# Scatters of an expert stage moved and spaced by memsets, in a fused attention and mixture-of-experts kernel

### What is the reference?

```python
x = x + attention(layernorm(x))          # x: 8 batches x 512 tokens x 128, 16 heads, causal, float32
x = x + moe(layernorm(x))                # 8 experts, 128 -> 512 -> 128
# moe:
logits = x_flat @ gate_w.T
probs = softmax(logits)
topk_probs, topk_idx = top_k(probs, 2)
hidden = relu(einsum('th,ehf->tef', x_flat, w1) + b1)
all_out = einsum('tef,efh->teh', hidden, w2) + b2
y = sum(take(all_out, topk_idx) * topk_probs)
```

### Which lines change?

- Batch 6: VectorE finishes its reciprocal roots and normalises its rows in group 2 of the last batch, before the first table of slots, instead of in group 3. All eight of its scatters follow the last step of attention on GpSimd.
- Batch 7: its eight scatters stand two to a slot in slots 15 to 18.
- A memset of 288 columns of a buffer that is no longer needed (`pause`) stands on GpSimd ahead of each scatter of batch 6, behind each scatter of batch 7, and behind each store of a result but the last.
- The ring of results has 16 places, not 8.
- The row numbers (`place`) are reduced straight into int32, by a maximum, without the separate conversion.

```diff
--- before.py
+++ after.py
@@ -61,14 +61,15 @@
 ROUNDS0 = (0, (SLOTS[0] - DIGITS) // ROUND + 1)
 ROUNDS = -(-NSLOTS // ROUND)
 TABLE = ROUNDS * ROUND + DIGITS - ROUND
-Y_RING = 8
+Y_RING = 16
+PAUSE = 288
+SET_STEPS = 11
 
 TAIL = dict(heads=0, norm=0, sorted6=1, attention=1, copy_attention=1, project=2, add=2, keep=4, best=4, second=5,
             count=8, stats=8, positions=9, place=10, moments=11, roots=12, normalise=15, blocks=15, lists=16, past=18, experts=19,
             slots=22, pack=25, scale=27, exps=28, weights=29)
 
-SCATTERS6 = {slot: 1 + number for number, slot in enumerate(range(1, 14, 2))}
-SCATTERS = {slot: number for number, slot in enumerate((15, 17, 18, 20, 21, 23, 24, 25))}
+SCATTERS = {slot: (2 * n, 2 * n + 1) for n, slot in enumerate((15, 16, 17, 18))}
 CLEARS = {16 + e: (e,) for e in range(E)}
 
 SUMS = {slot: 2 + slot % 2 for slot in range(SLOT_ENDS[0] + 4, SLOT_ENDS[1] + 4)} \
@@ -231,7 +232,6 @@
         oh = sb("oh", [P, TOPK, CH, E])
         rest, rt, pos = (sb(n, [P, CH, E]) for n in ("rest", "rt", "pos"))
         prod = sb("prod", [P, TOPK, CH, E])
-        dstf = sb("dstf", [P, TOPK, CH])
         picks = sb("picks", [P, CH, E], BF16)
         place = sb("place", [P, BATCH, TOPK, CH], I32)
         wgt = sb("wgt", [P, TOPK, TILES])
@@ -630,6 +630,14 @@
                     out=xs_dram, out_offset=bass.IndirectOffsetOnAxis(ap=place[:, b, k, c:c + 1], axis=0),
                     in_=xn2[:, b * CH + c, :], in_offset=None).then_inc(scattered[late_batch(b)], 16)
 
+            pauses = [0]
+
+            def pause():
+
+                pool.wait_ge(const_step, SET_STEPS + pauses[0])
+                pool.memset(Ks[:, 0, 0, 0:PAUSE], 0.0).then_inc(const_step, 1)
+                pauses[0] += 1
+
             def weigh_over(s):
 
                 pool.wait_ge(pv_done, s)
@@ -681,7 +689,9 @@
                 if g == 3 and b + AHEAD_QKV < BATCH:
                     score_x(b + AHEAD_QKV)
                 if last and g == 3:
-                    scatter(b - 1, 0)
+                    for number in range(CH * TOPK):
+                        pause()
+                        scatter(b - 1, number)
 
             third_k(0)
             pool.wait_ge(const_step, 10)
@@ -710,10 +720,11 @@
 
             for i in range(NSLOTS):
                 store_y(i)
-                if i in SCATTERS6:
-                    scatter(BATCH - 2, SCATTERS6[i])
-                if i in SCATTERS:
-                    scatter(BATCH - 1, SCATTERS[i])
+                if i < NSLOTS - 1:
+                    pause()
+                for number in SCATTERS.get(i, ()):
+                    scatter(BATCH - 1, number)
+                    pause()
 
 
         @block.scalar
@@ -1505,11 +1516,8 @@
                     dve.tensor_tensor(prod[:, :, :, :], oh[:, :, :, :],
                                       pos[:, :, :].unsqueeze(1).to_broadcast([P, TOPK, CH, E]), ALU.mult).then_inc(place_step, 1)
                 if part == 1:
-                    dve.wait_ge(place_step, b * 2 + 1)
-                    dve.tensor_reduce(dstf[:, :, :], prod[:, :, :, :], AX_X, ALU.add).then_inc(place_step, 1)
-                if part == 2:
-                    dve.wait_ge(place_step, b * 2 + 2)
-                    dve.tensor_copy(place[:, b, :, :], dstf[:, :, :]).then_inc(placed, 1)
+                    dve.wait_ge(place_step, b + 1)
+                    dve.tensor_reduce(place[:, b, :, :], prod[:, :, :, :], AX_X, ALU.max).then_inc(placed, 1)
 
             def blocks_of(rows, n):
 
@@ -1675,11 +1683,16 @@
                     if g == 2 and last:
                         if a == 1:
                             choose(b - 1)
+                        if a == 5:
+                            for n in range(9):
+                                refine_roots(b - 1, n // 3, n % 3)
+                            offset_roots(b - 1)
                         if a == 6:
                             positions(b - 1, psO)
-                            for part in range(3):
+                            for part in range(2):
                                 place_rows(b - 1, part)
-
+                            for c in range(CH):
+                                normalise(b - 1, c)
                         if a == 7:
                             for part in range(4):
                                 known_blocks(part)
@@ -1694,12 +1707,6 @@
                             first_slots(part)
                         pack_experts(0, 0)
                         pack_experts(0, 1)
-                    if g == 3 and last and a == 6:
-                        for n in range(9):
-                            refine_roots(b - 1, n // 3, n % 3)
-                        offset_roots(b - 1)
-                        for c in range(CH):
-                            normalise(b - 1, c)
                     if g == 2 and not first and not last:
                         if a == 0:
                             batch_moments(b - 1)
@@ -1719,7 +1726,7 @@
                         if a == 9:
                             positions(b - 1, psO)
                     if g == 0 and b >= 2:
-                        if a < 3:
+                        if a < 2:
                             place_rows(b - 2, a)
                         if a in (3, 4, 6):
                             refine_roots(b - 2, 2, (3, 4, 6).index(a))
```

### What does the profiler show before the change?

One profiled execution on the slowest core, in us unless ns is written; L12 is line 12 of the kernel. 1 busy time (PEld: TensorE's weight loads), 2 busy tenths in 40 slices (PEclk: granted clock), 3 DMA queues, 4 the chain that ended last, 5 costly groups with the idle time before them and its releaser, 6 DMA issues.

```text
span 526.9 us, 14330 instructions
## 1 busy us (share of the span) xinstructions
PE 468.9 (89%) x4121; PEld 330.4 (63%) x4121; DVE 416.6 (79%) x1519; ACT 358.0 (68%) x782; POOL 286.2 (54%) x579
## 2 busy tenths in 40 slices
PE   3898999999999999999999999989787789999981
PEld 1644646656545555555565556459677689998971
DVE  6888888998998999899898898875656555557865
ACT  7476777767767876876877858875546457776750
POOL 5513454454666766666667665725555555545532
PEclk9859999999999999999999999999999899999997
DMA  7324233133233233233233325812122222225553
GB/s 226 127 85 132 70 101 105 52 105 100 71 110 114 73 102 115 79 100 111 85 99 117 92 81 172 232 46 64 52 71 78 82 67 74 70 83 176 178 171 101
DMA packets 49453, 54.92 MB, mean 104 GB/s; under 512 B 6563, under 2 KB 41553, under 8 KB 49376
## 3 DMA queue, kind: packets, MB, share of 16 engines
q1 hardware_dynamic: 44736, 45.18, 29.6%
q0 software_dynamic: 4320, 8.47, 4.8%
q10 hardware_dynamic: 320, 0.36, 0.2%
HBM read 34.96 MB, written 17.90 MB: 100 GB/s over the span
## 4 chain that ended last, share of the span: by engine, by line
PE 54%; DVE 26%; ACT 6%; issue 6%; another core or an unknown queue 4%; DMA 3%; POOL 1%; ACTq 1%; POOLq 0%; SPq 0%; DVEq 0%
PE psO L1046 11%; DVE psS L1360 9%; PE psS L1009 8%; PE psT L1208 7%; DVE maxs L1363 6%; PE psM L1219 5%; PE psO L1219 5%; PE psT L1022 4%; PE psS L1208 2%; ACT PT L822 2%; PE psS L1198 2%; PE psS L1012 1%; DVE xn L1289 1%; DVE maxs L1360 1%
## 5 line engine op out<-in xcount | busy, mean ns | idle before, releaser
L822 ACT ACTIVATE PT<-psT 128x512 f32<-128x512 f32 x320 | 172.4, 597 | 70.7 <-PE psO L1046 45.8
L1360 DVE CUSTOM_DVE_ANT_0 psS<-mask_row,psS 128x512 f32<-128x512 bf16 (+1 forms) x232 | 142.8, 624 | 27.5 <-PE psS L1009 27.3
L1009 PE MATMUL psS<-Ks,Qs 96*128 96x128 bf16 (+3 forms) x512 | 134.2, 310 | 11.4 <-DVE maxs L1363 6.4
L598 POOL TENSOR_SCALAR_AFFINE_SELECT PT<-PT 128x512 f32<-128x512 f32 x124 | 76.7, 633 | 70.2 <-ACT PT L822 68.4
L706 POOL DMA_INDIRECT token_y<-Qs,y_row x71 | 70.9, 998 | 75.9 <-DVE Qs L1761 41.8
L1022 PE MATMUL psT<-Qs,Ks 108*128 108x384 bf16 (+3 forms) x512 | 109.0, 299 | 2.8 <-ACT PT L822 2.1
L1009 PEld LDWEIGHTS psS<-Ks,Qs 96*128 96x128 bf16 x512 | 50.6, 99 | 56.3 <-DVE maxs L1363 25.4
L629 POOL DMA_INDIRECT sorted_x<-xn,place x64 | 63.2, 987 | 30.8 <-issue 11.3
L1363 DVE TENSOR_REDUCE maxs<-psS 128x2 f32<-128x512 f32 (+3 forms) x120 | 76.2, 671 | 3.3 <-PE psS L1012 2.6
L1046 PE MATMUL psO<-PT,Vs 128*32 128x512 f32 (+3 forms) x1024 | 75.8, 436 | 0.5 <-ACT PT L822 0.5
L1022 PEld LDWEIGHTS psT<-Qs,Ks 108*128 108x128 bf16 x512 | 44.0, 97 | 30.0 <-ACT PT L822 9.9
(11 more groups left out here) (260 smaller groups left out, 749.8 us busy)
## 6 DMA issues: line engine op xcount, KB each, us to landing
Qs<-q_parts SPq DMA_DIRECT2D x96, 96.0 KB
Ks<-k_parts SPq DMA_DIRECT2D x95, 96.0 KB
xs_t<-sorted_x SPq DMA_DIRECT2D x71, 65.0 KB
w_sb<-in_L_ffn_w SPq DMA_DIRECT2D x16, 256.0 KB
k_parts<-kparts SPq DMA_DIRECT2D x8, 384.0 KB, 3.2
q_parts<-qparts SPq DMA_DIRECT2D x8, 384.0 KB, 3.4
x_all<-in_L_attn_x SPq DMA_DIRECT2D x8, 256.0 KB, 4.9
v_all<-token_y SPq DMA_DIRECT2D x4, 512.0 KB
```

What stands on the lines that cost most here:

```text
L598: pool.affine_select(out=square, in_=square, compare_op=ALU.is_ge, fill=0.0, base=0, pattern=[[0, GH], [1, P]], channel_multiplier=-1).the ...
L822: act.activation(PT[:, n * T:(n + 1) * T], psT[:, bank, :], ACT.Exp).then_inc(prob_done[bank], 1)
L1009: last = pe.matmul(psS[:, bank, c0:c0 + n], Qs[0:QK_ROWS, g, h, j * P:n], Ks[0:QK_ROWS, g, h, 0:n], start=True, stop=alone)
L1360: dve.tensor_tensor_reduce(src, mask_row[:, (CH - 1 - j) * P:], src, 1.0, NEG, ALU.add, ALU.max, maxs[:, par, j, h:h + 1]).then_inc(scores ...
```

### How fast was the old version?

| what | value |
|---|---|
| time, median of 3 runs | 508.35 us (507.99 to 508.76) |
| profiled execution, span | 526.9 us |
| TensorE busy | 468.9 us (89%) |
| VectorE busy | 416.6 us (79%) |
| ScalarE busy | 358.0 us (68%) |
| GpSimd busy | 286.2 us (54%) |
| indirect DMAs of results, `store_y` | 71, mean 998 ns |
| indirect DMAs of sorted rows, `scatter` | 64, mean 987 ns |

### What happened to the run time?

The edit cost 0.75% of the run time.

The changed kernel takes 511.84 us (510.35 to 512.90, five runs), the kernel before 507.99 us in the same comparison (506.26 to 508.76): the ratio is 1.0075, 95% interval 1.0056 to 1.0093, so 3.9 us slower. The forecast was 502.0 us.

What follows compares the result with a forecast made beforehand. TensorE was taken to bound the expert slots only after the scatters, with unknown-queue waits before. Saving 10 us for batch 6 plus half of batch 7's made 15 us, cut to 6 us: 502.0 us from 508.35, range 492 to 510 us.

Steps and rivals of the forecast that it cites:

- these 24 us: Expert stage, stores 0 to 27 of the results: 75.4 us for 27 slots where 51 us would do.
- unknown queue: What the profile's chain of waits named for 23% of the stretch from 340 to 430 us, some 20 us.
- batch 6's part of it: Waits put down to the unknown queue around batch 6's scatters in the expert slots; removing them would save some 10 us.
- The pieces: Waits in the expert slots put down to the unknown queue; removing batch 6's and half of batch 7's would save 15 us.
- the forecast's 51 us for 27 slots: Expert stage: 27 slots at 1.9 us each, the TensorE pace seen once the scatters are over.
- The whole gain of the forecast: Expert slots: 15 us saved if the pieces go as assumed, cut to 6 us for an unprofiled run.
- the warning sign: Profiled span 526.9 us, 18.6 us above 508.35 us: unprofiled runs may have few pieces, so 6 us was taken.
- indirect DMAs with 0.30 us between them: On GpSimd in the expert slots: the pieces fall where these stand, with ScalarE idle 3.51 us behind one.
- GpSimd falls behind in the slots with scatters: Slots 15 to 18, batch 7's scatters: a backlog of 12 us, six slots, which a ring of 16 holds.
- the forecast's way to a slower kernel: Memsets and backlog hold results back, VectorE's sums wait, TensorE behind them: 512 us; chance of slower 0.18.
- 3 us of its work moves: VectorE, with the change: 3 us of its work moves; no gain or cost in time was given.
- VectorE loses eight small conversions: VectorE, with the change: eight small conversions fall away; no gain in time was given.

### Why was the prediction wrong?

The main cause of the 3.9 us: the change brings about 3 us of VectorE work for batch 6 (ten small operations for the reciprocal roots, then four normalisings of 128 columns) from behind the first table of slots to a place ahead of the last steps of attention, where TensorE waits for VectorE. Put into the kernel before by itself, this move made it 4.7 us slower (512.91 against 508.21 us, ratio 1.0104, 1.0055 to 1.0152). Taken out of the changed kernel, with all else kept, it left 508.23 us against 508.52 us, ratio 1.0000 (0.9978 to 1.0022). No run moved the roots or the normalisings alone, so how the cost is shared between them isn't known.

How it costs, as far as single profiles show. In the changed kernel's trace TensorE stands idle for 0.80 us before the weighing of the last batch's third group of heads, for the row positions that VectorE makes behind the roots. The clock granted to it then falls to 0.50 of full speed, 1.2 of its 2.4 GHz, and the weighing takes 4.05 us where it took 2.42. In the first slots the clock is down again (0.75 and 0.68 in two windows of 3 us), behind 4 us in which TensorE was busy for 1.87 us. From the last transpose of the maxima in attention to the fourth slot the changed kernel takes 23.0 us, the kernel before 18.3 us in one profile and 19.4 us in another, the changed kernel with the old VectorE order 18.6 us. All profiles with the old order lie between 18.3 and 19.4 us there, all with the move between 20.8 and 23.5 us. The slots behind don't tell the kernels apart: from the fourth to the 61st the changed kernel takes 114.9 us and a second profile of the kernel before 114.9 us. Moving the roots behind the positions and leaving the normalisings where they were didn't help: the wait became 3.03 us at the scaling of the heads, the clock fell for longer, and the kernel took 512.16 us.

The clock fall is no fixed price. With the move alone in the kernel before, the profiled execution had waits of 0.80 and 0.97 us and a full clock, and 20.8 us in that stretch. By the Trainium skill, "TensorE: Matmul & The Clock Gate", "What's actually happening", a gate passes half of the clock pulses or all of them by how busy TensorE has been recently. The 0.50 in this trace, behind 3 us in which TensorE was busy for 2.00 us, agrees with that. That a wait of the same length in the other trace was followed by no fall is measured here, and its cause stays open.

Point by point:

- "Of these 24 us the chain puts some 20 us down to an unknown queue", and batch 6's part of it can be saved. This is the step that failed. The pieces were there, but in one profiled execution only: a second profile of the same kernel has a span of 510.4 us, no such pieces, and the results of slots 0 and 27 at 356.24 and 414.48 us, 58.2 us apart and not 75.4. So of the 24 us over the forecast's 51 us for 27 slots 17 belonged to that one execution, and 7 us stayed in a profile without the pieces. The whole gain of the forecast was built on the pieces. The prediction saw the warning sign, a profiled span 18.6 us over the timed median, about as much as the pieces, and still took 6 us; zero was the right number.
- That the pieces come from indirect DMAs with 0.30 us between them: wrong too. The kernel before, profiled again, and the changed kernel without memsets have the same spacing and no pieces.
- The memsets take 0.37 us each (forecast 0.3), an indirect DMA with one 1.48 us (forecast 1.6), and GpSimd falls behind in the slots with scatters: right. That this holds back the end was the forecast's way to a slower kernel, and it isn't what happened: with memsets and crowded scatters but VectorE's old order the kernel is level with the one before. The time named for that case, 512 us, was reached for another reason, so that figure was luck.
- "3 us of its work moves" was said of VectorE and given no price. This is the term that was missing from the sum: put at nothing without a reason, it was worth +4.7 us alone.
- "VectorE loses eight small conversions", without a price. Seven of them stand in attention; the six between 60 and 330 us took 0.75 us each on average, and without the conversions all five traces are some 2 us shorter between the transposes of the maxima at about 60 us and the last ones, 272.4 to 272.5 us against 274.4 to 274.6. Timed alone this was 1.2 us (ratio 0.9979, 0.9955 to 1.0002).

The sum as measured: +4.7 us for the move, -1.2 us for the conversions, and +0.4 us that is left for memsets, crowded scatters and the ring of 16 out of 3.9 us; the changed kernel with the old order, 0.3 us below the kernel before, leaves them 0.9 us. Each of these has an uncertainty of one to two and a half microseconds. What the memsets cost in the presence of the move stays open in the timed runs: without them the changed kernel took 509.42 us (ratio 1.0031, 0.9996 to 1.0066), 2.4 us less, with intervals that overlap. The two profiles don't put it on the memsets: the kernel without them takes 115.0 us from the fourth slot to the 61st, the one with them 114.9 us, and it is 1.5 us shorter ahead of the fourth slot, where its weighing ran at full clock and took 1.7 us less, before any memset.

What stays open as well is what the unknown queue of the first profile was. By the Trainium skill, "NOTIFIC — the notification-queue block", "Overflow: three behaviours, one of which stalls the engine", a full queue of notification records can be set to stall the engine that produces them. No run here shows whether that happened.

### What carries over to other kernels?

Compare the profiled span with the timed median before reading a profile: if it is longer by about as much as the wait that you want to remove, take a second profile first, for that wait may not be in the timed runs. When a block of small operations is moved forward on an engine that works through its instructions in program order, as VectorE does in these timelines, list what stands behind its new place and who waits for that; swapping it behind the first such thing only hands the delay to the next. A tiny conversion on the path can cost more than the reduction before it: let the reduction write the type that is wanted.

### What did the runs show of the hardware?

- Small VectorE operations on four columns, 0.15 us each as a rule, took 0.5 to 0.6 us at times while GpSimd was busy: the square at 335.64 us in the changed kernel took 0.59 us and ended at 336.23, and an affine select of GpSimd ran from 335.56 to 336.20. A VectorE conversion of eight columns took 0.17 us at 340.30 us in the second profile of before and 2.16 us at 339.35 us in the first, across three affine selects of GpSimd (339.67 to 341.47 us). By the Trainium skill, "SBUF — State Buffer", "Who interferes with whom", a VectorE operation with two SBUF inputs contends with a GpSimd instruction that reads SBUF, and casts can take the port pair that the two engines share; the square, which started behind the affine select and ended with it, agrees. The long conversion started 0.32 us ahead of the first of its affine selects, and why it lasted over all three isn't shown.
- A wait of 0.80 us on TensorE was followed by some 3 us at half clock in the profile of the changed kernel, and by none in those of two kernels with the same wait at the same place, the changed kernel without memsets and the kernel before with the move alone: the weighing behind it took 4.05, 2.36 and 2.36 us. Without memsets the clock fell later, in the first slots (0.56 from 350 to 353 us); with the move alone it didn't fall in the whole stretch. The profile of one execution says what can happen, and how often only repeated times do.
- The same kernel's profiled span was 526.9 us once and 510.4 us once, with timed medians of 508 us. The difference lies in the slots: from the fourth to the 61st they took 133.5 and 114.9 us.
